# New loop orders in a two-layer transformer kernel on eight cores, and a weight split moved behind the first normalisation

## What was changed

The same instructions are issued, except for nine fillers; their order changes in both loops, on all four compute engines.

- Opening: `BUSY[0]` goes from 20 to 14 fillers and the second block from 8 to 5. `proj["vector_weights"]` stands behind `vector_norm`.
- Layer 0: all four loops have a new order. On VectorE `clamp(q-1, 2)`, `clamp(q-1, 3)`, `lone(q, 5)` and `glu(q-1, 2)`, `glu(q-1, 3)` follow each other behind the last maxima of the quad; on TensorE `rows(quad)` stands behind `weighted(quad - 1, 2)` at the start of its own quad, no longer at the end of the quad before, and a part stands between it and the first transposed scores. On GpSimd each quad begins with a `late` and `hidden(q-1, 0)`.
- Layer 1: the ticks of one head become loops over pairs; values and keys stand ahead of the first transposed scores, odd maxima behind the queries, `up` ahead of `turn`.

```diff
-BUSY = (20, 4, 9, 13, 2, 11)
+BUSY = (14, 4, 9, 13, 2, 11)
...
-            keep_busy(nc, k["idle"], bank[:, 0, :], 8)
+            keep_busy(nc, k["idle"], bank[:, 0, :], 5)
...
-            proj["vector_weights"](dve)
...
             norm["vector_norm"](dve)
+            proj["vector_weights"](dve)
             norm["vector_low"](dve)
...
             for quad in range(0, NG0 + 1):
                 maxima(quad + 1, 0)
                 weighted(quad - 1, 2)
+                rows(quad)
+                route_turn(quad)
+                part(quad, 0, 0)
                 transposed(quad, 0)
-                part(quad, 0, 0)
+                maxima(quad + 1, 1)
                 part(quad, 0, 1)
+                part(quad, 1, 0)
                 turned(quad - 1)
                 transposed(quad, 1)
-                maxima(quad + 1, 1)
-                route_turn(quad)
-                part(quad, 1, 0)
+                maxima(quad + 1, 2)
+                down(quad - 1, 1)
+                route_bias(quad)
                 part(quad, 1, 1)
-                maxima(quad + 1, 2)
+                maxima(quad + 1, 3)
                 transposed(quad, 2)
-                down(quad - 1, 1)
                 part(quad, 2, 0)
-                maxima(quad + 1, 3)
-                route_bias(quad)
+                part(quad, 2, 1)
                 transposed(quad, 3)
                 weighted(quad, 0)
-                part(quad, 2, 1)
+                part(quad, 3, 0)
+                maxima(quad + 1, 4)
                 transposed(quad, 4)
-                maxima(quad + 1, 4)
                 weighted(quad, 1)
-                part(quad, 3, 0)
                 part(quad, 3, 1)
+                transposed(quad, 5)
                 maxima(quad + 1, 5)
-                transposed(quad, 5)
                 down(quad, 0)
-                rows(quad + 1)
...
             for quad in range(0, NG0 + 1):
+                lone(quad, 2)
+                maxima(quad, 4)
+                gate(quad - 1, 3)
+                maxima(quad, 5)
+                clamp(quad - 1, 2)
+                clamp(quad - 1, 3)
+                lone(quad, 5)
+                glu(quad - 1, 2)
                 glu(quad - 1, 3)
-                clamp(quad - 1, 3)
-                accumulate(quad - 1, 0)
                 maxima(quad + 1, 0)
                 gate(quad, 0)
+                maxima(quad + 1, 1)
+                accumulate(quad - 1, 0)
+                gate(quad, 1)
                 normalise(quad - 1)
-                maxima(quad + 1, 1)
-                clamp(quad, 0)
-                gate(quad, 1)
                 maxima(quad + 1, 2)
                 glu(quad, 0)
-                lone(quad + 1, 2)
+                clamp(quad, 0)
                 accumulate(quad - 1, 1)
+                route_acc(quad)
+                gate(quad, 2)
                 maxima(quad + 1, 3)
-                gate(quad, 2)
-                route_acc(quad)
                 clamp(quad, 1)
                 glu(quad, 1)
-                maxima(quad + 1, 4)
-                gate(quad, 3)
-                glu(quad, 2)
-                maxima(quad + 1, 5)
-                lone(quad + 1, 5)
-                clamp(quad, 2)
...
-            for quad in range(0, NG0 + 1):
+            for quad in range(-1, NG0 + 1):
+                late(quad - 1, 3)
+                up(quad - 1, 2)
+                exp(quad - 1, 4)
+                late(quad, 0)
+                split(quad - 1, 0)
+                up(quad - 1, 3)
                 tanh(quad - 1, 3)
                 exp(quad - 1, 5)
+                kept(quad - 1)
                 rows(quad)
-                kept(quad - 1)
-                late(quad - 1, 3)
                 exp(quad, 0)
+                route_turn(quad + 1)
                 up(quad, 0)
+                tanh(quad, 0)
+                split(quad - 1, 1)
+                late(quad, 1)
                 exp(quad, 1)
-                split(quad - 1, 1)
-                route_turn(quad)
-                late(quad, 0)
+                tanh(quad, 1)
                 up(quad, 1)
-                tanh(quad, 0)
                 exp(quad, 2)
-                split(quad, 0)
-                late(quad, 1)
-                tanh(quad, 1)
+                late(quad, 2)
                 exp(quad, 3)
                 tanh(quad, 2)
-                late(quad, 2)
-                up(quad, 2)
-                exp(quad, 4)
-                up(quad, 3)
...
-            for quad in range(-1, NG0):
-                hidden(quad, 1)
+            for quad in range(0, NG0 + 1):
+                late(quad - 1, 1)
+                hidden(quad - 1, 0)
+                late(quad - 1, 2)
+                hidden(quad - 1, 1)
+                split(quad - 1, 0)
+                hidden(quad - 1, 2)
+                late(quad - 1, 3)
+                hidden(quad - 1, 3)
                 late(quad, 0)
-                late(quad, 1)
-                late(quad, 2)
-                split(quad, 0)
-                hidden(quad, 2)
-                late(quad, 3)
-                hidden(quad, 3)
-                split(quad, 1)
-                hidden(quad + 1, 0)
+                split(quad - 1, 1)
...
+            def row(p):
+                if 1 <= p < NK:
                     if p == 1:
                         pe.wait_ge(g["v_done"], 3)
+                    else:
+                        pe.wait_ge(g["zts_ready"], p - 1)
                     att["tensor_row"](pe, p)
+            def maxima(p, i):
+                if 1 <= p < NK:
+                    att["tensor_maxima"](pe, 2 * p + i)
+            def keys(p):
+                if 2 <= p < NK:
+                    if p == 3:
                         pe.wait_ge(route["acc_ready"], 1)
+                    if 4 <= p:
+                        pe.wait_ge(g["v_done"], min(p + 1, VU))
+                    att["tensor_keys"](pe, p)
+            def queries(p):
+                if 2 <= p < NK:
+                    if p == 2:
                         pe.wait_ge(g["v_done"], 3)
+                    att["tensor_queries"](pe, p)
+            def made_values(p):
+                if 1 <= p <= 4:
+                    pe.wait_ge(att["k_done"], p + 3)
+                    tensor_values(pe, NT + p - 1)
+            def first_values(p):
+                if p == 0:
+                    pe.wait_ge(att["row_kept"], 1)
+                    tensor_values(pe, 2)
+                    pe.wait_ge(g["v_done"], 2)
+                    tensor_values(pe, 3)
...
+            for pair in range(-1, NK + 1):
+                queries(pair + 2)
+                maxima(pair + 1, 1)
+                made_values(pair)
+                weighted(pair - 1, 1)
+                transposed(pair, 1)
+                route_turn(pair)
+                out(pair - 1, 3, NK - 3)
+                up(pair)
+                turn(pair - 1)
+                route_bias(pair)
+                maxima(pair + 2, 0)
+                weighted(pair, 0)
+                row(pair + 1)
+                keys(pair + 3)
+                out(pair + 1, 0, 3)
+                first_values(pair + 1)
+                transposed(pair + 1, 0)
+                down(pair)
+            moe["tensor_down"](pe, NK - 1)
+            att["tensor_weighted"](pe, H - 1)
...
+            for pair in range(-1, 7):
+                row(pair + 1)
+                maxima(pair + 2, 0)
+                second_value(pair + 1)
+                route_top(pair + 1)
+                keys(pair + 3)
+                accumulate(pair)
+                maxima(pair + 2, 1)
+                third_value(pair + 1)
+                queries(pair + 3)
+                normalise(pair)
+                route_acc(pair + 1)
+                made_values(pair + 1)
+            att["vector_low"](dve)
+            moe["vector_accumulate"](dve, NK - 1, link)
+            att["vector_normalise"](dve, NK - 1)
+            upd["vector_gate"](dve)
...
+            for pair in range(-2, NK + 1):
+                high_p(pair - 1, 0)
+                route_turn(pair - 1)
+                first_value(pair + 2, 2)
+                queries(pair + 1)
+                made_values(pair - 1)
+                exp(pair - 1, 1)
+                turned(pair - 2)
+                high_p(pair - 1, 1)
+                relu(pair - 1)
+                split(pair)
+                keys(pair + 2)
+                first_value(pair, 3)
+                exp(pair, 0)
...
+            for pair in range(-1, 7):
+                low(pair + 1, 0)
+                low(pair + 1, 1)
+                split(pair + 2)
```

More of the change, by code:

```diff
@@ new lines, in made_values, with transposed @@
+            def made_values(p):
[8 more added lines that the diff above has]
+                    tensor_values(pe, 3)
+            def transposed(p, u):
+                if 0 <= p < NK:
+                    att["tensor_transposed"](pe, 2 * p + u)
@@ new lines, in down, with up, turn, route_turn @@
+            def down(p):
+                if 0 <= p < NK - 1:
```

(96 more changed lines are left out.)

108 lines of the change are left out of this document (removed).

## What the kernel has to compute

```python
xn = _layernorm(x)
s = _L0_attn_ref(xn, ...)     # 16 heads of 8, a global token, block-causal mask of 64
g = _silu(_L0_ffn_ref(xn, ...))   # 8 experts, top 2: clipped gate/up, gate*sigmoid(1.702*gate)*(up+1), down
x = x + s * g
xn = _layernorm(x)
s = _L1_attn_ref(xn, ...)     # 16 heads of 64, relative bias by head
g = _silu(_L1_ffn_ref(xn, ...))   # 15 routed experts, top 3, and a shared one: relu(x W1 + b1) W2 + b2
x = x + s * g
```

## Where the time went without the edit

| | us |
|---|---|
| median of 3 runs (205.15 to 205.26) | 205.26 |
| the profiled execution | 205.22 |
| its span, the slowest core (core 7) | 203.4 |
| spans of all cores | 200.4 to 203.4 |

### Profiler output for the unedited kernel

One profiled execution on the slowest core, in us unless ns is written; L12 is line 12 of the kernel. 1 busy time (PEld: TensorE's weight loads), 2 busy tenths in 40 slices (PEclk: granted clock), 3 DMA queues, 4 the chain that ended last, 5 costly groups with the idle time before them and its releaser, 6 DMA issues. The chain is left out here.

```text
span 203.4 us, 4557 instructions; the slowest of 8 cores (200.4 to 203.4 us)
## 1 busy us (share of the span) xinstructions
PE 187.0 (92%) x1775; PEld 109.5 (54%) x1775; DVE 147.1 (72%) x315; ACT 119.3 (59%) x201; POOL 92.1 (45%) x107
## 2 busy tenths in 40 slices
PE   7999999998899889899878889799999999999992
PEld 2444233336355452654664443477676677768881
DVE  0745788999999999986858479867668585663342
ACT  2234333975878586599520156575968778586550
POOL 8490211058527723965610401454547373565730
PEclk9997999999999999999999999999999999999998
DMA  4982998103110300200000680000000000000000
GB/s 150 174 325 50 155 266 204 58 3 100 31 55 21 90 23 0 58 23 2 19 3 0 174 342 3 0 0 5 0 3 3 2 3 0 3 0 3 3 0 26
DMA packets 11348, 12.11 MB, mean 60 GB/s; under 512 B 632, under 2 KB 9128, under 8 KB 11200
## 3 DMA queue, kind: packets, MB, share of 16 engines
q1 hardware_dynamic: 11184, 11.55, 21.0%
q10 hardware_dynamic: 144, 0.28, 0.4%
HBM read 11.66 MB, written 0.17 MB: 58 GB/s over the span
## 5 line engine op out<-in xcount | busy, mean ns | idle before, releaser
L1295 POOL TENSOR_TENSOR a_pl<-a_p,a_ph 128x1024 f16<-128x1024 f32 (+1 forms) x16 | 33.6, 2099 | 34.5 <-ACT a_ph L1288 34.5
L673 POOL TENSOR_TENSOR e_hid<-e_th,e_up 128x512 f32<-128x512 f32 x15 | 20.6, 1373 | 27.6 <-DVE e_th L665 17.6
L124 PE MATMUL bank<-idle 128*128 128x512 f16 x88 | 25.7, 427 | 2.2 <-POOL idle L1086 1.3
L1282 ACT ACTIVATE a_p<-bank 128x1024 f32<-128x1024 f32 x16 | 16.4, 1024 | 14.6 <-PE bank L1273 11.0
L531 ACT ACTIVATE a_pt<-bank 128x1024 f32<-128x1024 f32 (+2 forms) x24 | 21.1, 879 | 1.9 <-PE bank L518 1.7
L1230 DVE TENSOR_REDUCE a_mx<-bank 128x2 f16<-128x1024 f32 x16 | 19.6, 1226 | 1.0 <-PE bank L1219 0.3
L477 DVE TENSOR_REDUCE a_top<-bank 128x2 f16<-128x384 f32 (+2 forms) x24 | 19.0, 819 | 0.8 <-PE bank L450 0.5
L613 POOL TENSOR_TENSOR w_gul<-w_gu,w_guh 128x512 f16<-128x512 f32 x8 | 9.2, 1154 | 17.6 <-ACT w_guh L609 17.6
L700 PE MATMUL bank<-w_down,e_hid 128*128 128x128 f32 x128 | 16.4, 281 | 0.8 <-issue 0.8
L1288 ACT ACTIVATE a_ph<-a_p 128x1024 f16<-128x1024 f32 x16 | 16.9, 1056 | 0.3
L124 PEld LDWEIGHTS bank<-idle 128*128 128x128 f16 x88 | 9.2, 107 | 14.4 <-issue 6.6
(11 more groups left out here) (204 smaller groups left out, 481.7 us busy)
## 6 DMA issues: line engine op xcount, KB each, us to landing
han<-rb_scratch SPq DMA_DIRECT2D x3, 1024.0 KB, 13.0
w_gu<-in_gu SPq DMA_DIRECT2D x8, 256.0 KB, 7.3
w_e<-in_e SPq DMA_DIRECT2D x4, 512.0 KB, 8.0
w_late<-in_late SPq DMA_DIRECT2D x16, 96.0 KB, 2.0
w_down<-in_down SPq DMA_DIRECT2D x1, 1024.0 KB, 10.8
more<-in_more SPq DMA_DIRECT2D x1, 553.0 KB, 6.0
w_proj<-in_proj SPq DMA_DIRECT2D x1, 512.0 KB, 8.9
first<-in_first ACTq DMA_DIRECT2D x1, 269.5 KB, 4.5
```

The lines of the kernel that those rows point to most:

```text
L124: nc.tensor.matmul(out, idle[:, 0:P], idle[:], start=True, stop=True)
L673: nc.gpsimd.tensor_tensor(hid[:, u % 4, :], th[:, u % 3, :], up[:, u % 3, :], ALU.mult).then_inc(s["hid_done"], 1)
L1282: nc.scalar.activation(p32[:, t % 2], st[:], ACT.Exp).then_inc(s["exp_done"], 1)
L1295: nc.gpsimd.tensor_tensor(pl[:, t % 2, some], p32[:, t % 2, some], ph[:, t % 2, some], ALU.subtract).then_inc(s["lo_ready"], 1)
```

## Expected

In layer 0 VectorE was the bound, its busy time hiding waits for GpSimd; TensorE streams in layer 1. 203.4 - 5.7 - 1.4 - 0.95 = 195.35, plus 1.8 around the span and 0.6: 197.8 us, range 195.6 to 201.6.

## On the chip

New time over old: 0.958, so faster.

The kernel after takes **196.56 us** (median of four runs, 195.62 to 197.0) where the kernel before takes 205.22 us beside it: ratio 0.958, 95% interval 0.955 to 0.961. It is 8.7 us faster; the forecast was 197.8 us. The profiled execution took 196.84 us. In the list of cores core 4 is the slowest, as core 7 was before, and core 3 the fastest.

What follows compares the result with a forecast made beforehand.

Steps and rivals of the forecast that it cites:

- The bound: Layer 0's long quads: VectorE busy 18.13 of 18.20 us, 2.3 us of it held by GpSimd; floor near 15.9 us.
- Layer 0, 5.7 us: Layer 0's gain: 4.2 us in three quads, 0.6 for the last rows wait, 0.9 at the end.
- The walk of the quads: Layer 0's loop stepped through by old durations: quads of 13.8, 16.3 and 16.3 us, 4.2 us less in all.
- The queues: SP's late loads behind the later splits in layer 0 stay hidden with over 4 us each; uncovered, each costs 2 us.
- The opening, 1.4 us: Opening: earlier normalisation and nine fewer fillers gain the slowest core 1.4 us (upper bound) or 0.4 us (lower).
- Layer 1, 0.95 us: Layer 1: first-pair waits of 0.91 and 0.49 us go, last down 0.25 us later; net 0.95 us gained.
- The slips, +0.6 us: Allowance over the whole kernel for small releases that a walk misses: 0.6 us added to the forecast.
- The clock: TensorE's clock fall on the slowest core: 3.4 us at 1.2 GHz, taken as 1.4 us and kept in the forecast.
- (d): Rival, 7%: TensorE's clock stays low through the opening, up to 207.8 us; sign: clock below 1.00 over 5 us.
- (a): Rival, 10%: no core that decides loses its clock, 1.4 us less, 196 us.
- (b): Rival, 25%: a new layer 0 wait, for rows or the accumulate, costs 1 us a quad: 199.3 to 202 us.
- (c): Rival, 3%: the loops gain nothing, since TensorE's stream is the bound everywhere: 204 to 205 us.

Runs made afterwards that it cites:

- thin_before: The kernel before with GpSimd's two large steps of layer 0's loop cut from 512 to 32 columns, no order changed: 199.34 us, ratio 0.9722.
- lone_late: The kernel after with the quad's last lone step moved on VectorE from ahead of two glu to behind them: 200.98 us, ratio 0.983.
- pool_late: The kernel before with GpSimd's order alone changed: split(quad, 0) and hidden(quad, 2) ahead of late(0) to late(2) in each quad: 213.38 us, ratio 1.042.
- open_only: The kernel before with the opening's change alone (19 fillers for 28, VectorE's weight split behind the normalisation): 204.43 us, ratio 0.9957.
- spread: The kernel after with two single 512-column fillers in the opening, behind the last projection's weights part and behind the route's logits: 196.12 us, ratio 0.9581.

## Looking back

### Why the prediction was right, and where its sizes were off

**The bound** was read rightly: VectorE "never waits", but its busy time held waiting for GpSimd. `thin_before` is the direct proof (5.8 us), `lone_late` the converse.

**Layer 0, 5.7 us**: 6.35 us measured alone, 6.2 us in undisturbed cores (`tensor_rows` to the residual's transposes, 71.80 us in core 0 before, 65.61 in core 3 after). The walk of the quads was the best step: 13.66, 16.23, 16.30 for 13.8, 16.3, 16.3, and 50.73 - 46.19 = 4.5 us for 4.2 in all (the prediction read 50.6 for the 50.73). The way out gave 6.2 - 4.5 = 1.7 us for 1.5. Of VectorE's 2.3 us a quad 2.0 came out, as said, since TensorE's stream is next; the 0.15 us wait for the accumulate was 0.29.

**The queues**: the late loads stayed hidden. `pool_late` shows what they cost without cover, 2.27 us each, the 2 us landing of the prediction and the delay that carries through four engines.

**The opening, 1.4 us**, is the term that was mis-sized: 0.8 us alone. The step that failed was to take the slowest core's own gain for the chip's. First statistics and low half of x, in core 7 before and in core 5 after, the latest:

```profile
5.07 0.87 DVE L144 BATCH_NORM_STATS2 n_stats<-x 128x6 f32<-128x128 f32 x4 [5.07 <-DMA x<-in_x]
11.56 0.70 DVE L159 TENSOR_TENSOR xl<-bank,xh 128x512 f16<-128x512 f32 x1 [2.04 <-ACT xh L187]
```

```profile
6.45 0.87 DVE L144 BATCH_NORM_STATS2 n_stats<-x 128x6 f32<-128x128 f32 x4 [6.45 <-DMA x<-in_x]
11.32 0.70 DVE L159 TENSOR_TENSOR xl<-bank,xh 128x512 f16<-128x512 f32 x1
```

Core 7 took 11.56 - 5.07 = 6.49 us from one to the other before; every core takes 4.87 or 4.88 us after. So the gain of such a core is real, 1.6 us. But core 0, whose x came last before, took only 10.89 - 5.38 = 5.51 us and has 0.6 us to gain, and the latest low half of x on the chip went only from 11.56 to 11.32 us, since there x itself arrives late. The bound of 0.4 us was nearer. Besides, a core that fell before could now fall doubly: in five of the nine executions of `open_only` that count the slowest core has a mean clock of 0.983, as the doubly fallen core of the kernel after has, and in none of 48 of the kernel before. Of the two mechanisms, power went from 1.65 to 1.03 us, and nine fillers were worth 0.8 us in early cores (0.9 forecast).

**Layer 1, 0.95 us**: 1.0 us alone and 0.9 us in undisturbed cores (98.35 to 97.45 us from the residual's transposes to the end). The 0.91 and 0.49 us waits of the earlier trace rows are gone.

**The slips, +0.6 us**, were not needed: with 6.2 + 0.9 the path from the first `tensor_rows` to the end came out 7.1 us shorter for the 6.65 of the sum.

**The clock.** The forecast kept one fall of 1.4 us on the slowest core. The slowest core of the profiled run had a double one. Its span adds up: 203.4 - 6.2 - 0.9 - (11.56 - 8.80) + (2.9 - 1.4) = 195.0 us for 195.1. Part of (d) is thus in the result: 6.8 us of low clock is more than the 5 us that the prediction named as its sign, and far from the 18 us from which it would decide. (a) is about what `spread` comes to, 196.1 us. (b) did not come, but its place was right: the accumulate, at 0.3 us a quad and not 1. (c) is refuted by quads 2 us shorter.

**Who waited for whom.** In the quads the trace agrees with what the prediction told from the Trainium skill's "SBUF — State Buffer", section "Who interferes with whom": the lone step, which has two inputs in SBUF, waits for a GpSimd product that reads SBUF (1.23 us for 0.15). Its 0.4 us for the opening did not arise: the cast of GpSimd began second, at 7.88 us behind the split's 7.66, and it was the cast that waited. The same section's sentence that issue order decides who blocks is borne out there and by the `hidden` of 1.59 us.

### What to carry to other kernels

Busy time can hide waiting: compare the same instruction's duration alone and beside another engine's, and multiply the excess by its count; here clamps of 754 for 416 ns and lone steps of 518 for 156 ns were most of the 5.8 us that `thin_before` gained. Put such short steps in blocks in the other engine's idle time, and move all engines' orders together, with the loads that their steps release: one engine's order alone cost 8 and 14 us. On several cores price an opening by the core whose input is latest, and not by the one that happens to be slowest, and ask what it does to the cores that lose their clock.

### What the runs showed that was not expected

A single step of 0.15 us, two places later, cost 4.4 us of the kernel, 3.9 of them as waits of TensorE in three quads.

TensorE can be busy for all of 14 to 22 us and be granted 0.57 of its clock: ahead of it, from 11.5 to 13.3 us in core 4, stand the one-column and eight-column matmuls, and the fall may last twice as long as the one before (6.8 us, 2.9 us lost). Two 512-column fillers behind these short ones, 0.4 us, went with no fall in 16 profiled cores and with no mean clock below 0.994 in 96. Whether it is their place or their number that matters was not tried.

Holding moves rather than goes when one engine's order changes: in `pool_late` the lone steps were at 0.16 us, and the glu beside the split at 1.50 us.
